# A Mamba-like layer and a routed feed-forward on one core: products of zeros on TensorE, edge corrections on VectorE, convolution banks in a ring of four

## The chip, the cores and the metric

The kernel runs on one core of one Trainium2 chip. A core has TensorE (PE, matrix products), VectorE (DVE), ScalarE (ACT), GpSimd (POOL) and SyncE (SP, which here only issues DMAs). The engines run their own instruction streams and meet at semaphores. The metric is the device time of one execution in microseconds. The profiler's span, from the first to the last instruction, is about 3 us shorter.

## The reference, cut to what matters

The input x has 32 sequences of 256 tokens with 128 features, all float32. A projection to 512 channels is followed on the first 256 by a causal depthwise convolution of 4 taps, a Silu and a linear state space; the other 256 gate its output. Then come a projection back, a layer norm, and a feed-forward with one shared and eight routed experts (ternary weights, the best expert per token).

```python
xp = x @ in_proj_w.T + in_proj_b
x1, x2 = jnp.split(xp, 2, axis=-1)
u = jnp.transpose(x1, (0, 2, 1))
u = conv_general_dilated(u, conv_w, window_strides=(1,), padding=[(D_CONV - 1, 0)], feature_group_count=D_INNER)
u = silu(jnp.transpose(u + conv_b[None, :, None], (0, 2, 1)))
def step(h, u_t):
    h = dA * h + dB * u_t[..., None]
    return h, jnp.einsum('bdn,dn->bd', h, C_param)
x_gated = ys * silu(x2)
x = layernorm(x + x_gated @ out_proj_w.T + out_proj_b)
...
x = layernorm(x + shared_out + routed_out)
```

The input bias in_proj_b enters before the convolution. Where the window reaches before the start of a sequence there is padding, not bias. The kernel adds the bias's share of all four taps to the convolution's bias (tap_bias) and subtracts what is too much in the first three tokens of each sequence: these are the edge corrections.

## The kernel before, in words

**Convolution.** The 8192 tokens are 16 blocks of 512, two sequences each; channels lie on the partitions in two halves (h = 1 first, then h = 0). TensorE computes a half of a block in one PSUM bank in one of two ways. The plain way (L386) is one product with the projection's weights; ScalarE then scales it by the last and by the first tap (L610, L614, in last_and_first_tap), VectorE adds the two middle taps (L821), GpSimd adds the rest (L1307), and ScalarE applies Silu (L627). The full way (L380) is four products with weights that have a tap multiplied in, shifted against each other, and one small product (L382) that sets the first three tokens right; then Silu reads the bank. Half 1 always goes the plain way, half 0 the full way from block 2 on (FULL = 2).

**The full way's weights.** ScalarE scales the natural weights by the taps (L594, w_scaled). TensorE turns them (turn_taps, L355, four transposes into bank 7) and turns the edge column (edge_pad, L357, into bank 6). ScalarE copies both out (keep_taps, L602 and L603), and the first full product waits for these copies (taps_c). GpSimd makes the edge terms: partial products (L1286), a running sum over the taps (L1290), tap_bias (L1293), edge_pad (L1296), and the first three tokens of the tmp tiles of two blocks (L1299). The semaphore edges counts 16 steps before, and turn_taps waits for all of them.

**Order and buffers.** Every engine's order is written out by hand; an engine that waits holds up all that stands behind it. Before, the banks of the convolution are a ring of three pairs (AR, banks 0 to 5), so block k waits until block k-3 has been read. The rings of acc (three) and x (four) stay as they are. VectorE's spread (L846) transposes the result of Silu in 32x32 tiles for the state space, and between these its tables (L800 to L846) make the state space's matrices, which SP moves into place by DMA.

**State space.** It begins when the 32 transposes are done (a_tr): TensorE makes the states' inputs (chunk_states, L401), VectorE scans them (L862), TensorE makes outputs (L419, then L430, which waits for the scan of its pair). From the third pair on VectorE also prepares the expert weights (prepare_weights, L892 first), whose loads SP issues on a_tr as well (L315, L317). Then follow the gate and projection (L462, L480, L482), the routing, and the experts (L540 to L557) with row-wise scatters by GpSimd (L1363, L1380).

## Time and profile before

| | us |
|---|---|
| median of 3 runs | 406.37 (405.18 to 410.02) |
| the profiled execution's own time | 409.91 |
| its span | 406.9 |

| engine | busy us | share of the span |
|---|---|---|
| TensorE, products | 355.6 | 87% |
| TensorE, weight loads | 267.0 | 66% |
| VectorE | 302.3 | 74% |
| ScalarE | 236.7 | 58% |
| GpSimd | 203.5 | 50% |

The page gives busy time per engine, 40 slices of the span, and the chain of work that ended last. The shares are averages over stages: opening (0 to 14 us), convolution (to 81), state space (to 141), gate and projection with the routing (to about 265), experts (to 387), and the last scatters.
### The profile page before, as it was taken

How to read it: one execution, taken by the hardware profiler on the slowest of the kernel's cores; microseconds unless marked ns; L12 is line 12 of the kernel's file. 1: busy time of each engine (PE TensorE's matmuls, PEld its weight loads, DVE VectorE, ACT ScalarE, POOL GpSimd, SP SyncE). 2: the span in 40 equal slices, each digit the busy share in tenths (PEclk: the TensorE clock that was granted, in tenths of full speed). 3: DMA queues.
4: the chain of work that ended last, by engine and by line, in shares of the span. 5: the costliest groups of instructions: out<-in, count | busy, mean ns of one | idle time of the engine just before them, and what ended most of it. 6: DMA issues, size and time to landing. Idle time of an engine off the chain costs nothing.

```text
span 406.9 us, 8333 instructions
## 1 busy us (share of the span) xinstructions
PE 355.6 (87%) x2672; PEld 267.0 (66%) x2672; DVE 302.3 (74%) x1044; ACT 236.7 (58%) x465; POOL 203.5 (50%) x228
## 2 busy tenths in 40 slices
PE   3799999979999989998985976899999999999900
PEld 1344444434444467785764866799999999999900
DVE  7878976647788798889585844877877777888850
ACT  5699565445555569787555526345566565567520
POOL 5723232322100002153888887777777744546771
PEclk9999999989999999999988888999999999999975
DMA  5106582076430021111221241234233222221110
GB/s 154 52 26 106 123 158 55 0 240 219 178 142 3 0 80 53 53 52 58 68 68 52 56 107 55 67 81 104 68 99 97 89 67 73 74 60 41 52 52 19
DMA packets 46971, 32.58 MB, mean 80 GB/s; under 512 B 26721, under 2 KB 39777, under 8 KB 46929
## 3 DMA queue, kind: packets, MB, share of 16 engines
q1 hardware_dynamic: 41168, 18.01, 18.8%
q0 software_dynamic: 5184, 13.78, 9.4%
q8 instruction: 21, 0.34, 0.4%
q10 hardware_dynamic: 576, 0.27, 0.3%
q14 instruction: 22, 0.17, 0.1%
HBM read 16.16 MB, written 13.77 MB: 74 GB/s over the span
## 4 chain that ended last, share of the span: by engine, by line
PE 70%; POOL 13%; DVE 8%; issue 4%; ACT 1%; DMA 1%; SPq 0%; POOLq 0%; DVEq 0%; ACTq 0%
PE bank L380 11%; PE bank L543 8%; PE bank L554 7%; PE bank L557 7%; PE bank L540 7%; POOL sorted_rows L1363 7%; PE bank L401 6%; PE bank L419 5%; PE bank L386 4%; PE bank L462 4%; PE bank L430 4%; PE bank L482 3%; POOL kk L1342 2%; PE bank L480 2%; PE bank L513 2%
## 5 line engine op out<-in xcount | busy, mean ns | idle before, releaser
L1380 POOL DMA_INDIRECT out<-u_reg,e_reg x71 | 69.0, 972 | 36.3 <-ACT u_reg L753 23.8
L745 ACT ACTIVATE u_reg<-bank 128x512 f32<-128x512 f32 x71 | 42.4, 598 | 60.2 <-PE bank L543 57.2
L1363 POOL DMA_INDIRECT sorted_rows<-t_reg,slot x64 | 66.4, 1037 | 19.4 <-issue 17.8
L380 PE MATMUL bank<-work,late 128*128 128x512 f32 (+3 forms) x112 | 50.1, 590 | 0.0
L1342 POOL TENSOR_TENSOR kk<-var_a,half_neg 128x4 f32<-128x4 f32 x16 | 16.5, 1031 | 64.6 <-DVE var_a L1120 64.4
L543 PE MATMUL bank<-u_reg 128*128 128x128 f32 x284 | 45.6, 284 | 2.1 <-DVE u_reg L1154 2.1
L540 PE MATMUL bank<-u_reg 128*128 128x128 f32 x284 | 44.3, 279 | 2.0 <-ACT t_reg L691 2.0
L1307 POOL TENSOR_TENSOR work<-work 128x512 f32<-128x512 f32 x18 | 23.0, 1276 | 45.0 <-DVE work L821 44.9
L554 PE MATMUL bank<-u_reg 128*128 128x128 f32 x284 | 43.4, 275 | 0.0
L557 PE MATMUL bank<-u_reg 128*128 128x128 f32 x284 | 43.3, 275 | 0.0
L482 PE MATMUL bank<-w_ext,work 128*128 128x136 f32 x256 | 42.8, 293 | 0.0
L1183 DVE SCALAR_TENSOR_TENSOR u_reg<-e_reg,bank 128x128 f32<-128x128 f32 x71 | 24.5, 346 | 24.0 <-PE bank L557 22.5
L543 PEld LDWEIGHTS bank<-u_reg 128*128 128x128 f32 x284 | 38.5, 197 | 2.8 <-DVE u_reg L1154 2.7
L540 PEld LDWEIGHTS bank<-u_reg 128*128 128x128 f32 x284 | 38.5, 196 | 2.2 <-issue 2.1
L380 PEld LDWEIGHTS bank<-work,late 128*128 128x128 f32 x112 | 21.4, 191 | 26.9 <-issue 26.2
L554 PEld LDWEIGHTS bank<-u_reg 128*128 128x128 f32 x284 | 37.5, 192 | 0.2 <-issue 0.2
L557 PEld LDWEIGHTS bank<-u_reg 128*128 128x128 f32 x284 | 37.4, 192 | 0.0
L482 PEld LDWEIGHTS bank<-w_ext,work 128*128 128x128 f32 x256 | 37.1, 203 | 0.0
L1154 DVE COPY u_reg<-u_reg 128x512 f32 x71 | 31.2, 442 | 7.9 <-issue 6.7
L753 ACT ACTIVATE u_reg<-u_reg,late 128x128 f32<-128x128 f32 x71 | 33.1, 485 | 4.8 <-DVE late L1228 4.8
L480 PE MATMUL bank<-x_ext,e_reg 128*128 128x136 f32 x128 | 27.4, 297 | 9.1 <-DVE work L949 5.2
L821 DVE SCALAR_TENSOR_TENSOR work<-bank,small,work 128x510 f32<-128x510 f32 (+1 forms) x36 | 26.4, 736 | 11.6 <-ACT work L614 10.9
(207 smaller groups left out, 723.1 us busy)
## 6 DMA issues: line engine op xcount, KB each, us to landing
work<-xT SPq DMA_DIRECT2D x32, 256.0 KB, 2.7
sorted_rows<-o_reg POOLq DMA_DIRECT2D x6, 786.0 KB, 4.1
e_reg<-sorted_rows SPq DMA_DIRECT2D x71, 65.5 KB, 2.2
out<-u_reg,e_reg POOLq DMA_INDIRECT x71, 2.2
t_reg<-t_reg SPq DMA_DIRECT2D x8, 128.0 KB, 3.1
work<-ew SPq DMA_DIRECT2D x8, 128.0 KB, 3.0
t_reg<-ew SPq DMA_DIRECT2D x1, 1024.0 KB, 8.0
sorted_rows<-t_reg,slot POOLq DMA_INDIRECT x64, 2.4
```

Of the source, the lines that this page charges most:

```text
L380: mm(tap_columns(at, tap), w_taps[:, tap * P:(tap + 1) * P], seen_columns(xT_sb[k % XR], tap), start=(tap == 3), stop=False)
L480: mm(out_tile(k, j), xb[k % 3][:, cols], x_ext[:, :], start=True, stop=False)
L482: last = mm(out_tile(k, j), yT[k % 3][h][:, cols], w_ext[:, h, :], start=False, stop=(h == NH - 1))
L540: mm(bank[2 + j % 3][:, h * P:(h + 1) * P], w1T[:, h * P:(h + 1) * P], moving, start=True, stop=True)
L543: last = mm(bank[2 + j % 3][:, FF + h * P:FF + (h + 1) * P], ws[j % WS][:, 0, h * P:(h + 1) * P], moving, start=True, stop=True)
L554: mm(bank[D_BANK[j]][:, 0:DM], hs[j % 4][:, h * P:(h + 1) * P], w2T[:, h * P:(h + 1) * P], start=(h == 0), stop=(h == FH - 1))
L557: last = mm(bank[D_BANK[j]][:, DM:2 * DM], hs[j % 4][:, FF + h * P:FF + (h + 1) * P], ws[j % WS][:, 1, h * P:(h + 1) * P], start=(h == 0), ...
L745: af(hs[j % 4], bank[2 + j % 3][:, :], ACT.Silu).then_inc(S["d_act"], 1)
L753: af(yt[j % YR], fb[j % FR], ACT.Identity, bias=norm[n % NRING][:, 4, m:m + 1], scale=norm[n % NRING][:, 2, m:m + 1]).then_inc(S["d_y"], 1)
L1154: v.tensor_copy(ws[j % WS], routed[:, :, bass.ds(at, FF)]).then_inc(S["d_w"], 1)
L1363: g.indirect_dma_start(sorted_rows, bass.IndirectOffsetOnAxis(ap=slot[:, t:t + 1], axis=0), z_rows[:, t, :], None).then_inc(S[f"scat{b}"], 16)
L1380: g.indirect_dma_start(out, bass.IndirectOffsetOnAxis(ap=zs[j % ZN][:, DM:DM + 1].bitcast(I32), axis=0), yt[j % YR], None).then_inc(S[f"d_ ...
```

## The change

GpSimd first clears a 128x128 tile. TensorE multiplies it by itself, 4 products of 512 columns into bank 0, before it waits for the parameters and x; 2 more such products stand between the convolution and the state space, into the same bank. The edge terms move to VectorE, between the power tables and the products made of them, as a scan and a few small operations; edges now counts 8 steps, and turn_taps waits for 5. The taps are turned before block 2 and no longer before block 1. The banks of the convolution are a ring of four pairs (BR), all eight banks. ScalarE evacuates both halves of blocks 0 and 1 before it copies the turned taps.

The diff, in the order TensorE, ScalarE, VectorE, GpSimd:

```diff
+BR = 4
...
-        edge = late[:, 1280:1288].rearrange("p (k h) -> p k h", h=NH)
-        tap_part = late[:, 1288:1296].rearrange("p (h k) -> p h k", h=NH)
+        edge = late[:, 1280:1288]
+        tap_part = late[:, 1288:1296]
+        tap_lead = late[:, 1296:1304]
+        before_zero = [bass.AP(late[:, :].tensor, 1280 + TAPS - 2, dims) for dims in (
+            [[2048, P], [-1, TAPS - 1]], [[2048, P], [TAPS, NH], [0, BB], [-1, TAPS - 1]])]
+        warm = late[:, 1304:1432]
...
+            def keep_warm(n, to):
+                for m in range(n):
+                    mm(bank[to][:, :], warm, warm.rearrange("p (a m) -> p a m", a=1).broadcast_to([P, 4, P]), start=True, stop=True)
+
+            pe.wait_ge(S["warm_in"], 1)
+            keep_warm(4, 0)
             pe.wait_ge(S["params_in"], 16 * NPAR)
             pe.wait_ge(S["consts"], 8)
...
-                pe.wait_ge(S["edges"], EDGES)
+                pe.wait_ge(S["edges"], 5)
                 nc.tensor.transpose(bank[6][:, 0:P], edge_pad, ident[:, :]).then_inc(S["taps_t"], 1)
...
-                if k == 1:
+                if k == FULL:
                     turn_taps()
                 pe.wait_ge(S[f"xT_in{k % XR}"], 16 * (k // XR + 1))
                 for h in HALF_ORDER:
-                    at = bank[2 * (k % AR) + h]
-                    if k >= AR:
-                        if full(k - AR, h):
-                            pe.wait_ge(S["a_silu"], NH * (k - AR) + 1)
+                    at = bank[2 * (k % BR) + h]
+                    if k >= BR:
+                        if full(k - BR, h):
+                            pe.wait_ge(S["a_silu"], NH * (k - BR) + 1)
                         else:
-                            pe.wait_ge(S["a_conv"], 2 * n_part(k - AR, h))
+                            pe.wait_ge(S["a_conv"], 2 * n_part(k - BR, h))
...
+            pe.wait_ge(S["a_silu"], NH * (NBLK - BR + 1))
+            keep_warm(2, 0)
             pe.wait_ge(S["a_tr"], NH * NBLK)
...
-            for h in HALF_ORDER:
-                last_and_first_tap(0, h)
+            for k in range(FULL):
+                for h in HALF_ORDER:
+                    last_and_first_tap(k, h)
             keep_taps()
             act.wait_ge(S["consts"], 8)
             for k in range(NBLK):
-                if k + 1 < NBLK:
-                    for h in HALF_ORDER:
-                        if not full(k + 1, h):
-                            last_and_first_tap(k + 1, h)
+                if FULL <= k + 1 < NBLK:
+                    last_and_first_tap(k + 1, 1)
...
+            v.tensor_tensor(tap_part.rearrange("p (h k) -> p h k", h=NH), conv_w_sb,
+                            in_b_sb[:, 0:NH].rearrange("p (h a) -> p h a", a=1).broadcast_to([P, NH, TAPS]),
+                            ALU.mult).then_inc(S["edges"], 1)
+            dve.wait_ge(S["edges"], 3)
+            v.tensor_tensor_scan(edge, tap_lead, tap_part, 0.0, ALU.mult, ALU.add).then_inc(S["edges"], 1)
+            dve.wait_ge(S["edges"], 4)
+            v.tensor_scalar(edge_pad[:, 0:TAPS - 1], before_zero[0], -1.0, None, ALU.mult).then_inc(S["edges"], 1)
+            for r in range(2):
+                pair = work[:, (6176, 2048)[r]:(6176, 2048)[r] + NH * BLK].rearrange("p (h b t) -> p h b t", h=NH, b=BB)
+                v.tensor_scalar(pair[:, :, :, 0:TAPS - 1], before_zero[1], -1.0, None, ALU.mult).then_inc(S["edges"], 1)
+            v.tensor_tensor(tap_bias, conv_b_sb, edge.rearrange("p (h k) -> p h k", h=NH)[:, :, TAPS - 1], ALU.add)\
+                .then_inc(S["edges"], 1)
             dve.wait_ge(S["tb_act"], 3)
...
+            g.memset(warm, 0.0).then_inc(S["warm_in"], 1)
+            g.memset(edge_pad, 0.0).then_inc(S["edges"], 1)
+            g.memset(tap_lead, 1.0).then_inc(S["warm"], 1)
+            pool.wait_ge(S["warm"], 1)
+            g.memset(tap_lead.rearrange("p (h k) -> p h k", h=NH)[:, :, 0:1], 0.0).then_inc(S["edges"], 1)
...
-            g.memset(edge_pad, 0.0).then_inc(S["edges"], 1)
-            pool.wait_ge(S["params_in"], 16 * NPAR)
-            pool.wait_ge(S["consts"], 8)
-            g.tensor_tensor(tap_part, conv_w_sb, in_b_sb[:, 0:NH].rearrange("p (h a) -> p h a", a=1).broadcast_to([P, NH, TAPS]),
-                            ALU.mult).then_inc(S["edges"], 1)
-            for tap in range(TAPS):
-                pool.wait_ge(S["edges"], 2 + tap)
-                g.tensor_tensor(edge[:, tap, :], edge[:, tap - 1, :] if tap else zero.broadcast_to([P, NH]), tap_part[:, :, tap],
-                                ALU.subtract).then_inc(S["edges"], 1)
-            pool.wait_ge(S["edges"], 2 + TAPS)
-            g.tensor_tensor(tap_bias, conv_b_sb, edge[:, TAPS - 1, :], ALU.subtract).then_inc(S["edges"], 1)
-            for t in range(TAPS - 1):
-                tap = TAPS - 2 - t
-                g.tensor_tensor(edge_pad[:, t:t + 1], edge[:, tap, 0:1], zero, ALU.add).then_inc(S["edges"], 1)
...
-EDGES = 3 + TAPS + 3 * (TAPS - 1)
+EDGES = 8
```

Where AR stood in the bank's index on ScalarE and VectorE, BR stands now.

TensorE's order at the opening; work is x's ring, late holds the turned taps and small constants. Before:

```order
L386 MATMUL bank<-work,w_in 128x512 [waits xT_in0,consts,params_in]
L386 MATMUL bank<-work,w_in 128x512
L355 MATMUL bank<-ident,u_reg 128x128 [waits taps_s]
L355 MATMUL bank<-ident,u_reg 128x128 x3
L357 MATMUL bank<-ident,late 128x128 [waits edges]
L386 MATMUL bank<-work,w_in 128x512 [waits xT_in1]
L386 MATMUL bank<-work,w_in 128x512
L386 MATMUL bank<-work,w_in 128x512 [waits xT_in2]
L380 MATMUL bank<-work,late 128x512 [waits taps_c]
```

Now (L357 is the product of zeros, L398 the plain one, L367 and L369 the transposes, L392 the full ones):

```order
L357 MATMUL bank<-late 128x512 [waits warm_in]
L357 MATMUL bank<-late 128x512 x3
L398 MATMUL bank<-work,w_in 128x512 [waits xT_in0,consts,params_in]
L398 MATMUL bank<-work,w_in 128x512
L398 MATMUL bank<-work,w_in 128x512 [waits xT_in1]
L398 MATMUL bank<-work,w_in 128x512
L367 MATMUL bank<-ident,u_reg 128x128 [waits taps_s]
L367 MATMUL bank<-ident,u_reg 128x128 x3
L369 MATMUL bank<-ident,late 128x128 [waits edges]
L398 MATMUL bank<-work,w_in 128x512 [waits xT_in2]
L392 MATMUL bank<-work,late 128x512 [waits taps_c]
```

The five transposes moved behind block 1's two products, and four products stand in front of all.

ScalarE's order behind its two exponentials. Before (L610 and L614 the evacuations, L602 and L603 the copies of the taps, L590 the clearing of a table):

```order
L610 ACTIVATE work<-bank,small 128x512 [waits a_x1]
L614 ACTIVATE work<-bank,small 128x2x253
L610 ACTIVATE work<-bank,small 128x512 [waits a_x1]
L614 ACTIVATE work<-bank,small 128x2x253
L602 ACTIVATE late<-bank 128x512 [waits taps_t]
L603 ACTIVATE late<-bank 128x128
L610 ACTIVATE work<-bank,small 128x512 [waits a_x1,consts]
L614 ACTIVATE work<-bank,small 128x2x253
L610 ACTIVATE work<-bank,small 128x512 [waits a_x1]
L614 ACTIVATE work<-bank,small 128x2x253
L590 ACTIVATE t_reg<-small 128x2048
```

Now (L624 and L628, L616 and L617, L604):

```order
L624 ACTIVATE work<-bank,small 128x512 [waits a_x1]
L628 ACTIVATE work<-bank,small 128x2x253
L624 ACTIVATE work<-bank,small 128x512 [waits a_x1]
L628 ACTIVATE work<-bank,small 128x2x253
L624 ACTIVATE work<-bank,small 128x512 [waits a_x1]
L628 ACTIVATE work<-bank,small 128x2x253
L624 ACTIVATE work<-bank,small 128x512 [waits a_x1]
L628 ACTIVATE work<-bank,small 128x2x253
L616 ACTIVATE late<-bank 128x512 [waits taps_t]
L617 ACTIVATE late<-bank 128x128
L604 ACTIVATE t_reg<-small 128x2048 [waits consts]
```

The two copies moved behind the four evacuations of block 1.

TensorE's order at the seam between convolution (L382 or L394 last) and state space (L401 or L415). Before:

```order
L382 MATMUL bank<-ident,late 128x2x3
L401 MATMUL bank<-u_reg,e_reg 32x256 [waits tb_place_leave,a_tr,tb_place_enter,tb_place_toep]
L401 MATMUL bank<-u_reg,e_reg 32x256 x11
L419 MATMUL bank<-u_reg,t_reg 64x256 x8
L401 MATMUL bank<-u_reg,e_reg 32x256 x8
```

Now:

```order
L394 MATMUL bank<-ident,late 128x2x3
L357 MATMUL bank<-late 128x512 [waits tb_place_leave,a_silu,tb_place_enter,tb_place_toep]
L357 MATMUL bank<-late 128x512
L415 MATMUL bank<-u_reg,e_reg 32x256 [waits a_tr]
L415 MATMUL bank<-u_reg,e_reg 32x256 x11
L433 MATMUL bank<-u_reg,t_reg 64x256 x8
L415 MATMUL bank<-u_reg,e_reg 32x256 x8
```

Two products of zeros stand at the seam, and the wait for the last transposes (a_tr) stands behind them.

## Rows read from the trace of the kernel before

**Rows 1.** the page's chain of waits, share of the span by engine
```profile
PE 70%; POOL 13%; DVE 8%; issue 4%; ACT 1%; DMA 1%; SPq 0%; POOLq 0%; DVEq 0%; ACTq 0%
```

**Rows 2.** timeline of the opening: start us, us, engine, line, operation, tiles
```profile
1.04 0.21 POOL L1272 MEMSET ident<- 128x128 f32 x1
...
1.65 3.47 DVE L780 MEMSET e_reg<- 128x4096 f32 x1 [1.65 <-PEq L1445]
...
6.07 0.19 DVE L785 TENSOR_TENSOR u_reg<-u_reg 128x32 f32<-128x32 f32 x1 [0.94 <-ACT u_reg L587]
...
6.67 3.75 PE L386 MATMUL bank<-work,w_in 128*128 128x512 f32 x4 [6.67 <-DMA work<-xT]
...
7.64 1.22 DVE L801 TENSOR_TENSOR u_reg<-u_reg 128x1024 f32<-128x1024 f32 x1
...
9.85 0.67 ACT L610 ACTIVATE work<-bank,small 128x512 f32<-128x512 f32 x1
...
10.22 1.06 PE L355 MATMUL bank<-ident,u_reg 128*128 128x128 f32 x4
...
10.98 0.69 ACT L610 ACTIVATE work<-bank,small 128x512 f32<-128x512 f32 x1
...
13.03 2.96 DVE L821 SCALAR_TENSOR_TENSOR work<-bank,small,work 128x510 f32<-128x510 f32 x4
...
14.13 0.48 PE L357 MATMUL bank<-ident,late 128*128 128x128 f32 x1 [2.85 <-POOL work L1299]
...
14.64 0.60 ACT L602 ACTIVATE late<-bank 128x512 f32<-128x512 f32 x1 [2.40 <-PE bank L357]
...
15.13 0.27 ACT L603 ACTIVATE late<-bank 128x128 f32<-128x128 f32 x1
...
19.21 1.91 ACT L590 ACTIVATE t_reg<-small 128x2048 f32<-128x2048 f32 x1
```

**Rows 3.** chain in order of time: start us, us, what
```profile
14.61 4.76 PE bank L386 x6
19.36 3.41 PE bank L380 x8
...
23.86 3.41 PE bank L380 x8
...
102.37 1.27 PE bank L401 x16
```

**Rows 4.** stretches: window, length, busy us per engine, granted clock, DMA share, GB/s
```profile
14.20:80.00 65.80, 65.80 (x169) 30.85 (x170) 50.57 (x72) 46.99 (x69) 21.70 (x17) 1.00 0.38 76
84.00:141.00 57.00, 57.00 (x777) 26.97 (x774) 41.47 (x78) 29.22 (x63) 7.11 (x25) 0.97 0.38 132
83.86:87.27 3.41, 3.41 (x28) 1.43 (x28) 0.00 (x0) 1.40 (x4) 2.04 (x3) 0.52 0.90 237
206.74:210.15 3.41, 3.41 (x17) 3.41 (x17) 3.30 (x15) 1.06 (x2) 2.80 (x3) 0.52 0.20 59
195.00:265.00 70.00, 54.66 (x336) 47.34 (x335) 46.54 (x214) 32.76 (x69) 57.51 (x49) 0.88 0.26 69
```

**Rows 5.** timeline of TensorE at the seam between convolution and state space
```profile
83.66 3.60 PE L401 MATMUL bank<-u_reg,e_reg 64*32 64x256 f32 x24 [2.33 <-DVE u_reg L846]
87.19 1.37 PE L419 MATMUL bank<-u_reg,t_reg 64*64 64x256 f32 x16
```

**Rows 6.** the page's costly groups, GpSimd's addition: busy, mean ns, idle before
```profile
L1307 POOL TENSOR_TENSOR work<-work 128x512 f32<-128x512 f32 x18 | 23.0, 1276 | 45.0 <-DVE work L821 44.9
```

**Rows 7.** timeline of TensorE, two later idle times (in brackets)
```profile
144.11 1.95 PE L462 MATMUL bank<-work,w_in 128*128 128x512 f32 x4 [1.50 <-ACT work L673]
...
205.65 0.47 PE L480 MATMUL bank<-x_ext,e_reg 128*128 128x136 f32 x2 [1.94 <-ACT t_reg L691]
```

**Rows 8.** timelines of VectorE and TensorE around the fourth scan
```profile
95.17 1.41 DVE L892 TENSOR_REDUCE scales<-work 128x4 f32<-128x512 f32 x2 [0.63 <-DMA work<-ew]
...
100.24 0.99 PE L430 MATMUL bank<-work,o_reg 64*64 64x224 f32 x16
```

More of the change, by code:

```diff
@@ L240, in build @@
         S = {n: sem(n) for n in (
-            "params_in", "params_late", "consts", "tb_act", "tb_dve", "edges", "taps_s", "taps_t", "taps_c", "a_tmp", "a_add", "tb_zero", "tb_zero_dve", "tb_zero_act", "tb_place_toep", "tb_place_enter", "tb_place_leave", "tb_place_decay",
+            "params_in", "params_late", "consts", "tb_act", "tb_dve", "edges", "warm_in", "warm", "taps_s", "taps_t", "taps_c", "a_tmp", "a_add", "tb_zero", "tb_zero_dve", "tb_zero_act", "tb_place_toep", "tb_place_enter", "tb_place_leave", "tb_place_decay",
             "xT_in0", "xT_in1", "xT_in2", "xT_in3", "a_x1", "a_evac", "a_conv", "a_silu", "a_tr",
@@ L609, in last_and_first_tap @@
                 n = n_part(k, h)
-                af(acc[k % AR][h], bank[2 * (k % AR) + h][:, :], ACT.Copy, scale=conv_w_sb[:, h, TAPS - 1:TAPS])\
+                af(acc[k % AR][h], bank[2 * (k % BR) + h][:, :], ACT.Copy, scale=conv_w_sb[:, h, TAPS - 1:TAPS])\
                     .then_inc(S["a_evac"], 1)
@@ L614, in last_and_first_tap @@
                 af(tmp[k % 2][h].rearrange("p (b t) -> p b t", b=BB)[:, :, TAPS - 1:SEQ],
-                   bank[2 * (k % AR) + h][:, :].rearrange("p (b t) -> p b t", b=BB)[:, :, 0:SEQ - TAPS + 1], ACT.Copy,
+                   bank[2 * (k % BR) + h][:, :].rearrange("p (b t) -> p b t", b=BB)[:, :, 0:SEQ - TAPS + 1], ACT.Copy,
                    scale=conv_w_sb[:, h, 0:1]).then_inc(S["a_tmp"], 1)
@@ L626, in silus @@
                         act.wait_ge(S["a_add"], n_part(k, h))
-                    af(acc[k % AR][h], bank[2 * (k % AR) + h][:, :] if full(k, h) else acc[k % AR][h], ACT.Silu,
+                    af(acc[k % AR][h], bank[2 * (k % BR) + h][:, :] if full(k, h) else acc[k % AR][h], ACT.Silu,
                        bias=tap_bias[:, h:h + 1]).then_inc(S["a_silu"], 1)
-            for h in HALF_ORDER:
-                last_and_first_tap(0, h)
+            for k in range(FULL):
+                for h in HALF_ORDER:
+                    last_and_first_tap(k, h)
             keep_taps()
@@ L815, in conv @@
                         av = acc[k % AR][h].rearrange("p (b t) -> p b t", b=BB)
-                        x1 = bank[2 * (k % AR) + h][:, :].rearrange("p (b t) -> p b t", b=BB)
+                        x1 = bank[2 * (k % BR) + h][:, :].rearrange("p (b t) -> p b t", b=BB)
                         for m, tap in enumerate((2, 1)):
@@ L1281, in _ @@
             g.memset(kpad, 0.0).then_inc(S["tb_zero"], 1)
-            g.memset(edge_pad, 0.0).then_inc(S["edges"], 1)
-            pool.wait_ge(S["params_in"], 16 * NPAR)
-            pool.wait_ge(S["consts"], 8)
-            g.tensor_tensor(tap_part, conv_w_sb, in_b_sb[:, 0:NH].rearrange("p (h a) -> p h a", a=1).broadcast_to([P, NH, TAPS]),
-                            ALU.mult).then_inc(S["edges"], 1)
-            for tap in range(TAPS):
-                pool.wait_ge(S["edges"], 2 + tap)
-                g.tensor_tensor(edge[:, tap, :], edge[:, tap - 1, :] if tap else zero.broadcast_to([P, NH]), tap_part[:, :, tap],
-                                ALU.subtract).then_inc(S["edges"], 1)
-            pool.wait_ge(S["edges"], 2 + TAPS)
-            g.tensor_tensor(tap_bias, conv_b_sb, edge[:, TAPS - 1, :], ALU.subtract).then_inc(S["edges"], 1)
-            for t in range(TAPS - 1):
-                tap = TAPS - 2 - t
-                g.tensor_tensor(edge_pad[:, t:t + 1], edge[:, tap, 0:1], zero, ALU.add).then_inc(S["edges"], 1)
-                for r in range(2):
-                    pair = work[:, (6176, 2048)[r]:(6176, 2048)[r] + NH * BLK].rearrange("p (h b t) -> p h b t", h=NH, b=BB)
-                    g.tensor_tensor(pair[:, :, :, t], edge[:, tap, :].rearrange("p (h a) -> p h a", a=1).broadcast_to([P, NH, BB]),
-                                    zero.rearrange("p (h a) -> p h a", a=1).broadcast_to([P, NH, BB]), ALU.add).then_inc(S["edges"], 1)
             pool.wait_ge(S["edges"], EDGES)
```

## The prediction

> **What bounds the kernel now.** I read the shares of the chain of waits first. TensorE holds 70% of it, GpSimd 13%, and VectorE and ScalarE together 9% [rows 1]. So the next question is where TensorE waits or runs slowly, and the chain in order of time answers it for the two places that the change touches. In the opening TensorE stands still for 2.85 us until GpSimd's small edge operations release the transpose at L357, at 14.13 [rows 2]. Six records of L386 then take 4.76 us, 0.79 each, and the first full-tap product stands at 19.36. There eight L380 records take 3.41 us, 0.43 each [rows 3]. A block is then 4.50 us (19.36 to 23.86) [rows 3] and no other engine holds it up, so whatever brings the first full-tap product forward brings the end of the convolution forward by as much.
>
> The seam comes next: TensorE ends at 81.3, waits 2.33 us for VectorE's last transposes and starts the state space at 83.66. Its 24 records there take 3.53 us until L419 (87.19) [rows 5], against 1.27 us for 16 records of the same line later, at 102.37 [rows 3]. The granted clock is 0.52 in that stretch, and from 84 to 141 TensorE is again busy all the time, 57.00 of 57.00 us [rows 4].
>
> **The opening.** The old order of TensorE is two products (block 0), taps turned, edge transposed after GpSimd has done everything, block 1, then block 2. The change moves the turning behind block 1 and asks for 5 edge steps instead of 16. Term by term:
>
> Products of zeros: 4 products are 8 records. They can begin when GpSimd has set the zeros. It now sets a tile of that size from 1.04, in 0.21 us, and the new memset stands ahead of that place. VectorE's first instruction comes at 1.65 though it waits for nothing. So the bounds are 1.0 and 1.7 [rows 2]; I take 1.4. All eight at 0.85 end at 8.2, half at each level at 6.5. The first x lands at 6.67 [rows 2]. I put the first real product at 7.3, a delay of 0.6 us that costs nothing: ScalarE, its reader, is busy with the exponentials until 9.85 [rows 2].
>
> Blocks 0 and 1: 8 records at 0.43 end at 10.7; five transposes (four took 1.06 us at the low clock) end between 11.3 and 12.0. The edge column is no longer late: VectorE reaches its new operations behind the second power product, at 8.86 (7.64 and 1.22 long). A small operation of its kind takes 0.19 us [rows 2], so edge_pad, the third, is there by 9.6, and all seven cost up to 1.3 us; I take 1.0, since four of them wait for no result of the one before. Half 1 of block 2 is 0.85 more: TensorE is through it near 12.4.
>
> Half 0 of block 2 waits for the copies of the turned taps, and these now stand in ScalarE's order behind the evacuations of both halves of blocks 0 and 1. One half costs 1.13 us (9.85 to 10.98). Four halves end at 14.37; the two copies took 0.76 us (14.64 to 15.40) [rows 2], so the product can start at **15.2** instead of 19.36: 4.16 us earlier. If TensorE were cold throughout, ScalarE would be kept waiting a little; that case is a rival below.
>
> What was delayed in exchange: VectorE's tables and the first convolution pass go from 13.03 to 14.0. Its two passes of 0.74 us for the first half and GpSimd's addition of 1.28 us [rows 6] are done by 16.8. ScalarE needs the result for the first Silu, and ahead of that it clears a table for 1.91 us (L590) [rows 2]: not before 17.1. So this is hidden, barely; without that cover it would cost up to 1.0 us on ScalarE, which TensorE meets four blocks later at the earliest. GpSimd's four new memsets (0.21 us or less each) hold back the identity, whose first reader is the turning after 10 us: nothing. The ring of four removes a wait that TensorE did not have (it was never idle in the stretch [rows 4]): nothing by itself; it is what lets banks 6 and 7 hold the taps until block 3.
>
> **The gap this makes.** Between 12.4 and 15.2 TensorE has nothing to do: 2.8 us, with bounds 2.3 and 3.0. Will it be cold afterwards? The nearest rows are idle times of 2.33 us [rows 5] and 1.94 us [rows 7]: behind each the granted clock is 0.52 for 3.4 us [rows 4]. Behind 1.50 us, four records of 128x512 take 1.95 us, the high level [rows 7]. So I count half of 3.41 us, 1.7 us, as given back in block 2. Gain of the opening: 4.16 - 1.70 = **2.46 us**. The Trainium skill (TensorE: Matmul & The Clock Gate, the table of what matters for your kernels) advises against idle gaps of more than about 3 us between bursts of products. By that rule the 2.8 us would be harmless and the opening would gain 4.16; the trace disagrees at 1.94 us already.
>
> **The seam.** Two more products of zeros, 4 records of 0.43, run from the end of the convolution for 1.7 us. That leaves 0.6 us of the 2.33 idle, well under the 1.50 behind which the clock held [rows 7]. The state space's 24 records then cost 24 x 1.27/16 = 1.90 instead of 3.53: **1.63 us**. Bounds 0 (clock falls anyway) and 1.7. The zeros use bank 0, whose last reader is block 12's Silu, long past. Behind it, VectorE's first scan starts 1.6 us earlier too, because it waits for the same records, and L430 keeps its distance to it.
>
> What is late next: VectorE already waits for the expert weights, 0.63 us before 95.17 [rows 8]. Their transfers start on the same event as the state space, so relative to it they do not get earlier, and the wait grows to 2.3 us. The fourth scan stands behind it: it still starts 13.0 us after the state space's start (95.17 and the reductions' 1.41) and ends at 14.2, with 1.2 us for a scan; TensorE's fourth L430 asks for it at 16.6 before (100.24) and 14.95 now [rows 8]. So 0.75 us of slack is left and I cost this at nothing.
>
> **Sum.** 2.46 + 1.63 = 4.1 us. The profiled execution took 409.91 us with a span of 406.9, so it would be 405.8 with a span of 402.8. That run lies 3.5 us above the median of the three shown, 406.37; against the median the forecast is **402.3 us**.
>
> **Rivals.**
> A. *The clock survives the gap* (or the gap is shorter than 1.9 us). For it: 1.50 us did no harm, and 2.8 may fall luckily. Against: both longer idle times. Gain 4.16 + 1.63 = 5.8: 400.6 us. Chance 0.17. The rule of the skill's page named above gives this time.
> B. *The zeros do nothing for the clock*: the change doesn't do what it says. No row has a product of zeros. Then they end at 8.2 and blocks 0 and 1 run at 0.85 a record to 15.0, the turning ends at 16.2, the copies at 17.0; from 17.1 block 2 is as before. Gain 2.2 and nothing at the seam: 404.2 us. Chance 0.10.
> C. *The weights hold up the fourth scan*: a wait in place of the one removed. The DMA stretch is crowded (share 0.90 at 83.86 [rows 4]); from 0.75 us of later landing it decides, and it can take all of the 1.63. Time 403.9 us. Chance 0.07.
> D. *Slower*: between 195 and 265 TensorE waits again and again and its mean granted clock is 0.88 [rows 4]. Everything there moves, so idle times fall differently against the clock. Each further cold stretch of 3.4 us costs 1.7 us if fully busy. It decides from 4.1/1.7 = 2.4 stretches more than now; with three, 407.4 us. For it: idle times of 1 to 2 us stand there. Against: it can as well go the other way, and the idle times are set by the same work as before. Chance 0.06.
>
> The forecast has 0.55; 0.05 is left for what I have not seen. Without D the bounds reach from 400.6 to 404.2; the three runs shown spread from 405.18 to 410.02, so the median has about 1.3 us of its own. Range 399.2 to 405.6. Two per cent is 8.1 us, about what a measurement of this kernel can tell from no change. More than that needs A and at least one cold stretch less in the router's part: 0.06. Slower by it needs seven more than now: 0.02. The rest, 0.92, is within 2%.
>
> **What the new profile would show.** Right: a TensorE record of L357 before 2 us; first real product between 6.7 and 8.2 with records of 0.43; ScalarE's copies at 14.4; first full-tap product near 15.2 with 0.85 us records and 0.43 later; end of convolution near 79.0 (81.33 before); the state space's first 24 records in 1.9 us. Wrong: full-tap records of 0.43 at once (A), 0.85 before 12 us (B), an idle time before the fourth L430 (C). Most of all, an idle time of TensorE between 16 and 77 us would break the sum, since it says that another engine carries the convolution.

## The result

Over 20 runs each, the changed kernel takes a median of 405.88 us (403.60 to 408.25) and the kernel before 408.96 us (405.18 to 410.90). The ratio is 0.9935, with a 95% interval of 0.9911 to 0.9959; it is not the quotient of the two medians, which is 0.9925. It is faster, by 3.1 us between the medians and by 2.7 us by the ratio, where 4.1 were forecast. The forecast time of 402.3 us and its range, up to 405.6, lie below what was measured. One run below, 410.51 us in no_seam_zeros, came in a slower state of the chip, and the ratio of that kernel leaves it out.

| | us |
|---|---|
| this kernel, median of 20 runs | 405.88 |
| the profiled execution's own time | 407.82 |
| its span | 405.2 |

The chain of waits, share of the span by engine, answers to [rows 1]: GpSimd lost 3 points and issue 1, ScalarE and VectorE gained 2 each.

```profile
PE 70%; POOL 10%; DVE 10%; issue 3%; ACT 3%; DMA 1%; SPq 0%; POOLq 0%; ACTq 0%; DVEq 0%
```

The timeline of the opening, as in [rows 2] (start, length, engine, line, operation, tiles; in brackets the idle time ahead of it and what ended it):

```profile
0.99 5.14 PE L357 MATMUL bank<-late 128*128 128x512 f32 x8 [0.99 <-POOL late L1293]
...
6.20 0.20 ACT L600 ACTIVATE u_reg<-small 128x2 f32<-128x2 f32 x1 [2.31 <-DMA u_reg<-in_w_nat]
...
6.98 3.67 PE L398 MATMUL bank<-work,w_in 128*128 128x512 f32 x8 [0.86 <-DMA work<-xT]
...
9.34 0.16 DVE L815 TENSOR_TENSOR late<-small 128x8 f32<-128x8 f32 x1
...
9.74 0.17 DVE L821 TENSOR_SCALAR late<-late 128x3 f32<-128x3 f32 x1
...
10.42 0.67 ACT L624 ACTIVATE work<-bank,small 128x512 f32<-128x512 f32 x1
10.49 0.60 PE L367 MATMUL bank<-ident,u_reg 128*128 128x128 f32 x4
...
11.04 1.02 PE L398 MATMUL bank<-work,w_in 128*128 128x512 f32 x2
...
14.96 0.65 ACT L616 ACTIVATE late<-bank 128x512 f32<-128x512 f32 x1
15.44 0.34 ACT L617 ACTIVATE late<-bank 128x128 f32<-128x128 f32 x1
15.60 1.98 ACT L604 ACTIVATE t_reg<-small 128x2048 f32<-128x2048 f32 x1
...
15.83 6.23 PE L392 MATMUL bank<-work,late 128*128 128x512 f32 x8 [3.76 <-ACT late L617]
...
21.89 0.28 PE L394 MATMUL bank<-ident,late 128*128 128x6 f32 x2
```

The reader is to see four things. The products of zeros (L357) start at 0.99, and eight records take 5.14 us: at 0.43 each it would be 3.4, at 0.85 it would be 6.8, so the clock rose among them. Blocks 0 and 1 then run at the high level, 3.67 us for eight records. The edge terms on VectorE are done by 10 us. But everything that hangs on the parameters is 0.57 us late in this execution (6.20 against 5.63), ScalarE's copies end at 15.78, and TensorE has stood idle for 3.76 us when the first full-tap product starts. Its eight records take 6.06 us (15.83 to 21.89) where they took 3.4.

Stretches of the same trace, as in [rows 4] (window, length, busy us of PE, PEld, DVE, ACT and POOL with counts, granted clock, DMA share, GB/s):

```profile
14.40:15.80 1.40, 0.00 (x0) 0.00 (x0) 1.36 (x3) 1.40 (x5) 0.00 (x0) 0.50 0.00 0
15.83:21.00 5.17, 5.17 (x6) 2.19 (x7) 5.07 (x8) 5.14 (x6) 4.68 (x4) 0.50 0.00 0
22.00:80.50 58.50, 58.50 (x160) 27.60 (x158) 45.12 (x63) 37.48 (x57) 17.10 (x14) 1.00 0.42 81
82.85:85.26 2.41, 2.41 (x24) 0.90 (x24) 0.00 (x0) 1.74 (x4) 2.02 (x3) 1.00 0.78 240
```

The clock stands at 0.50 from the idle time until 21.0. After that TensorE is never idle up to the end of the convolution, 58.50 of 58.50 us: no other engine has become the bound.

TensorE at the seam, as in [rows 5]:

```profile
80.47 1.96 PE L357 MATMUL bank<-late 128*128 128x512 f32 x4
82.85 2.49 PE L415 MATMUL bank<-u_reg,e_reg 64*32 64x256 f32 x24 [0.42 <-DVE u_reg L871]
85.26 1.38 PE L433 MATMUL bank<-u_reg,t_reg 64*64 64x256 f32 x16
```

The zeros run from 80.47, 0.42 us of idle time is left, and the clock stays at 1.00. The 24 records of L415 take 2.41 us until L433, against 3.53. That is 1.12 us less and not 1.63.

VectorE and then TensorE around the fourth scan, as in [rows 8]:

```profile
92.70 1.41 DVE L917 TENSOR_REDUCE scales<-work 128x4 f32<-128x512 f32 x2
94.72 1.22 DVE L887 TENSOR_TENSOR_SCAN work<-work,bank 128x512 f32<-128x512 f32 x1 [0.61 <-PE bank L415]
```

```profile
98.31 0.99 PE L444 MATMUL bank<-work,o_reg 64*64 64x224 f32 x16
```

The wait for the expert weights did not grow to the 2.3 us that the prediction had: here the weights landed 9.85 us after the state space's start or earlier, and not 11.5. It is not the change that removed it. Over the traces the wait comes and goes (0.63 us in the trace before, none in before_again, 0.61 in seam_alone, 0.46 in taps_early).

### The profile page after: what moved, and what is told of

Same layout as the page of the kernel before. It is cut to its first block, busy times and chain, and to the rows that moved or that the text cites. A ratio compares the mean times of both kernels' runs of the same rounds, so it can differ in the third digit from the quotient of the medians.

```text
span 405.2 us, 8348 instructions
## 1 busy us (share of the span) xinstructions
PE 357.6 (88%) x2684; PEld 266.0 (66%) x2684; DVE 303.4 (75%) x1050; ACT 236.2 (58%) x465; POOL 196.0 (48%) x216
## 4 chain that ended last, share of the span: by engine, by line
PE 70%; POOL 10%; DVE 10%; issue 3%; ACT 3%; DMA 1%; SPq 0%; POOLq 0%; ACTq 0%; DVEq 0%
PE bank L392 12%; PE bank L557 8%; PE bank L568 7%; PE bank L571 7%; PE bank L554 7%; POOL sorted_rows L1375 7%; PE bank L415 5%; PE bank L433 5%; PE bank L476 4%; PE bank L444 4%; PE bank L496 3%; PE bank L398 3%; POOL kk L1354 2%; PE bank L494 2%; PE bank L527 2%
## 5 line engine op out<-in xcount | busy, mean ns | idle before, releaser
L392 PE MATMUL bank<-work,late 128*128 128x512 f32 (+3 forms) x112 | 52.7, 615 | 3.8 <-ACT late L617 3.8
L392 PEld LDWEIGHTS bank<-work,late 128*128 128x128 f32 x112 | 22.1, 199 | 32.4 <-issue 27.8
L496 PE MATMUL bank<-w_ext,work 128*128 128x136 f32 x256 | 41.8, 288 | 0.0
L496 PEld LDWEIGHTS bank<-w_ext,work 128*128 128x128 f32 x256 | 36.2, 199 | 0.0
L494 PE MATMUL bank<-x_ext,e_reg 128*128 128x136 f32 x128 | 27.1, 295 | 10.2 <-DVE work L974 5.1
```

Source lines behind the costliest of these rows:

```text
L392: mm(tap_columns(at, tap), w_taps[:, tap * P:(tap + 1) * P], seen_columns(xT_sb[k % XR], tap), start=(tap == 3), stop=False)
L494: mm(out_tile(k, j), xb[k % 3][:, cols], x_ext[:, :], start=True, stop=False)
L496: last = mm(out_tile(k, j), yT[k % 3][h][:, cols], w_ext[:, h, :], start=False, stop=(h == NH - 1))
```

## Experiments

All times are medians in us; kernels with one letter ran on one chip, beside the kernel before.

| kernel | chip | time | before | ratio (95%) |
|---|---|---|---|---|
| before_again | A | 409.42 | 408.91 | 1.0016 (0.9988 to 1.0043) |
| gap4 | A | 404.68 | 408.91 | 0.9899 (0.9859 to 0.9940) |
| no_open_zeros | A | 404.28 | 408.91 | 0.9892 (0.9851 to 0.9932) |
| no_seam_zeros | A | 405.69 | 408.91 | 0.9906 (0.9876 to 0.9936) |
| after_again | B | 405.58 | 408.32 | 0.9939 (0.9909 to 0.9970) |
| taps_early_no_open | B | 403.37 | 408.32 | 0.9883 (0.9848 to 0.9918) |
| edges_on_gpsimd | B | 404.81 | 408.32 | 0.9912 (0.9881 to 0.9944) |
| no_zeros | B | 405.53 | 408.32 | 0.9931 (0.9905 to 0.9956) |
| seam_alone | C | 408.21 | 408.40 | 0.9995 (0.9965 to 1.0025) |
| no_open_again | C | 403.84 | 408.40 | 0.9899 (0.9864 to 0.9934) |
| ring3_no_open | C | 404.35 | 408.40 | 0.9907 (0.9873 to 0.9942) |
| taps_early | C | 402.26 | 408.40 | 0.9864 (0.9828 to 0.9901) |
| taps_early_no_seam | D | 402.97 | 408.87 | 0.9863 (0.9832 to 0.9893) |
| taps_early_again | D | 401.89 | 408.87 | 0.9844 (0.9814 to 0.9875) |

Theory 1 says that the idle time which the change makes ahead of its first full-tap product costs part of the gain, through the clock. Theory 2 says that something other than idle time makes that product late and slow, and theory 3 that products of zeros do not count for the clock. A further rival is that the zeros are what makes the opening fast.

### The kernels themselves once more

> The kernel before, unchanged, for a second trace of its opening and for the spread of its spans. All theories: ratio 1.000 within 0.25%. If the landing of the parameters varies from run to run by itself, ScalarE's first activation stands elsewhere than at 5.63 us; if it is fixed by the program, at 5.6 again. Theory 1: the granted clock of the runs goes in steps of 0.004, a cold stretch of 3.4 us more or less, and the span with it by 1.5 to 2 us.

> The changed kernel, unchanged, on the same chip as the three next to it. Ratio 0.9935 within 0.3% by all theories. Theory 1 (the idle time ahead of the first full-tap product lets the clock fall): spans near 403.6 where one cold stretch of 3.4 us follows it, near 405.3 where two do, and never the 402 of the kernels that have no such idle time.

The spans come in groups. The 12 runs of after_again have spans of 401.6 to 402.0 (four), 403.2 to 404.3 (seven) and 405.1 (one). The expectation that 402 would never be seen was wrong. The 20 runs of the result fall into the same groups: 401.2 and 401.5 (two), 402.9 to 403.8 (fourteen), 405.2 to 405.5 (four). after_again's profiled execution is one of the fastest group, and in TensorE's timeline nothing fell:

```profile
11.35 1.02 PE L398 MATMUL bank<-work,w_in 128*128 128x512 f32 x2
15.19 3.68 PE L392 MATMUL bank<-work,late 128*128 128x512 f32 x8 [2.82 <-ACT late L617]
```

The idle time is 2.82 us here, with the parameters there at 5.58, and the eight records behind it take 3.5 us. So the same opening has three outcomes in its traces: no cold stretch, that is, none at the low level of the clock (state space from 79.66), one of 3.4 us (from 81.33, in the trace of no_seam_zeros, idle time 3.18), or 6.8 us (from 82.85, idle time 3.76). The parameters' landing moves by itself: ScalarE's first activation stands at 5.24 to 5.63 us in every other trace, with or without zeros; 6.20 is an outlier.

The kernel before varies too. TensorE in before_again:

```profile
13.95 0.34 PE L357 MATMUL bank<-ident,late 128*128 128x128 f32 x1 [2.77 <-POOL work L1299]
14.12 4.44 PE L386 MATMUL bank<-work,w_in 128*128 128x512 f32 x6
18.39 1.02 PE L380 MATMUL bank<-work,late 128*128 128x512 f32 x2
```

```profile
11.50:14.80 3.30, 0.85 (x3) 0.56 (x4) 3.26 (x5) 1.04 (x2) 2.68 (x9) 1.00 0.21 71
14.90:18.20 3.30, 3.30 (x5) 1.35 (x4) 2.33 (x4) 2.59 (x6) 2.15 (x2) 0.50 0.03 6
```

The first full-tap product stands at 18.39 here, and at 18.32 in seam_alone, which leaves TensorE's order in the opening as it was; in the trace that the prediction used it stands at 19.20 in TensorE's timeline and at 19.36 in the chain. The clock's course differs. In before_again it was already high at 11.5 and low again from 14.9, behind the idle time of 2.77 us; seam_alone shows the same behind 2.40 us. In the trace before, all records up to 18.67 us have the length of the low level.

### The idle time ahead of the first full-tap product

gap4 fills it:

```diff
                         if k == FULL:
+                            keep_warm(4, 4)
                             pe.wait_ge(S["taps_c"], 2)
```

> The changed kernel with four more products of zeros (into bank 4, the bank that half 0 of block 2 is about to write) between half 1 and half 0 of block 2. Theory 1, the clock: the 3.76 us in which TensorE stands still in front of the first full-tap product let the clock fall, and the 3.4 to 6.8 us at the low level behind them give back 1.7 to 2.7 us. Then the idle time is under 0.5 us here, the eight full-tap records of block 2 take 3.4 us instead of 6.06, and the kernel is 1.7 to 2.7 us faster than the changed kernel: a ratio to the kernel before of 0.987 to 0.989. Theory 2, the product starts late and runs slowly for a reason other than idle time (ScalarE's copies, which are no earlier here; the banks): 0.993 as for the change, records of 0.85 us still there. Theory 3, products of zeros do not count for the clock: also 0.993, with a fall of the clock although TensorE is busy.

```profile
0.99 6.21 PE L357 MATMUL bank<-late 128*128 128x512 f32 x8 [0.99 <-POOL late L1294]
7.04 3.60 PE L399 MATMUL bank<-work,w_in 128*128 128x512 f32 x8
...
11.02 1.02 PE L399 MATMUL bank<-work,w_in 128*128 128x512 f32 x2
11.88 3.60 PE L357 MATMUL bank<-late 128*128 128x512 f32 x8
15.31 3.58 PE L393 MATMUL bank<-work,late 128*128 128x512 f32 x8
18.73 0.28 PE L395 MATMUL bank<-ident,late 128*128 128x6 f32 x2
```

The product starts at 15.31, no earlier than before, and its eight records take 3.42 us. The spans of the six runs are 401.6 to 402.7. It is 0.9 to 1.2 us faster than the changed kernel (405.58 and 405.88, on other chips, with overlapping intervals), less than the 1.7 to 2.7 expected; a part of that is that some runs of the changed kernel lose nothing. Theory 2 and theory 3 fall by this trace: ScalarE's copies are no earlier, the product is as late as before and fast, and what kept the clock up was products of zeros.

no_open_zeros, and no_open_again with the same edit:

```diff
             pe.wait_ge(S["warm_in"], 1)
-            keep_warm(4, 0)
```

> The changed kernel without its four products of zeros at the start (those at the seam stay). Theory 1: blocks 0 and 1 run at 0.85 us a record from 6.7 to about 13.5, the turning ends near 14.6, half 1 of block 2 near 16 and the first full-tap product starts near 16.3, but there is no idle time ahead of it and so no fall of the clock. So the opening comes out level with the changed kernel or up to 1.5 us faster: ratio 0.990 to 0.994. Theory of the change, the zeros are what makes the opening fast: 2 to 3 us slower than the changed kernel, 0.998 to 1.001. It also tells whether the parameters' landing (5.63 us before, 6.20 with the change) has to do with the products of zeros: 5.6 here if so, 6.2 if not.

> The changed kernel without its products of zeros at the start, a second time, on another occasion: 404.3 again, ratio 0.989 to 0.991, and spans of 401.5 to 403 without the groups near 403.6 and 405.3 that the changed kernel has. If the difference of 1.3 us to the changed kernel was chance, 0.9935 to 0.994.

```profile
6.56 5.38 PE L397 MATMUL bank<-work,w_in 128*128 128x512 f32 x8 [6.56 <-DMA work<-xT]
...
12.32 1.02 PE L397 MATMUL bank<-work,w_in 128*128 128x512 f32 x2
15.12 3.68 PE L391 MATMUL bank<-work,late 128*128 128x512 f32 x8 [1.77 <-ACT late L616]
```

Eight records take 5.22 us instead of 3.5, TensorE is through half 1 of block 2 1.3 us later than in gap4, and the full-tap product starts at 15.12 all the same: ScalarE sets that moment. TensorE's idle time shrinks to 1.77 us, behind which the clock did not fall, and to 0.60 us in no_open_again, with the product at 15.39. The spans of the twelve runs are 401.5 to 403.0; of the 32 runs of the changed kernel eight have 403.0 or less. So **in the order that the change has, its products of zeros at the start cost 1.3 to 2.0 us** (404.28 and 403.84 against 405.58 and 405.88, each on another chip): they make TensorE early for an engine that is not, and behind the wait that they lengthen the clock fell in two traces of three.

### The seam

```diff
             pe.wait_ge(S["a_silu"], NH * (NBLK - BR + 1))
-            keep_warm(2, 0)
```

This is no_seam_zeros. no_zeros also lacks the zeros at the start, and taps_early_no_seam is the same edit on top of taps_early (below). seam_alone adds keep_warm(2, 2), the wait for its bank and the clearing of the zeros' tile to the kernel before, at the same place.

> The changed kernel without its two products of zeros at the seam. Theory 1: the state space's first 24 records take 3.5 us again instead of 2.4, so it is 1.1 us slower than the changed kernel, ratio 0.996. By the prediction's price 1.6 us, ratio 0.9975. If the seam's zeros do nothing: 0.9935.

> The changed kernel without any product of zeros. If an idle time of 2.33 us at the seam lets the clock fall in every run, it is 1.1 us slower than the kernel that lacks only the zeros at the start (404.28): 405.4, ratio 0.9920. If it does in some runs only, as the one trace without the seam's zeros suggests (no fall there), 404.3 to 405.4, with spans in two groups 1.1 us apart.

> The kernel before with the two products of zeros at the seam and nothing else of the change (GpSimd clears their tile behind its constants). Traces so far: 24 records of the state space take 3.5 us where the clock has fallen and 2.4 where not, whatever stands at the seam; an idle time of 2.33 us let it fall in three traces of four. So 0.8 to 1.1 us faster than the kernel before, ratio 0.9975 within 0.3%, and 2.4 us for the 24 records. By the prediction's price 1.63 us, 0.996. If the seam's zeros do nothing, 1.000.

> The kernel with early copies of the taps and products of zeros at the start (402.26 before), without the two products of zeros at the seam. If the clock falls in the 2.33 us there in every run: 1.1 us slower than the same kernel with them on the same chip. If it falls in some runs only, or part of the 1.1 us is lost again in the waits behind 195 us: 0 to 0.8 us slower. By the prediction's price: 1.6 us slower.

TensorE at the seam of no_seam_zeros:

```profile
81.33 2.47 PE L414 MATMUL bank<-u_reg,e_reg 64*32 64x256 f32 x24 [2.33 <-DVE u_reg L870]
83.73 0.51 PE L432 MATMUL bank<-u_reg,t_reg 64*64 64x256 f32 x4
```

and of no_zeros:

```profile
80.44 3.44 PE L412 MATMUL bank<-u_reg,e_reg 64*32 64x256 f32 x24 [2.33 <-DVE u_reg L868]
83.81 0.65 PE L430 MATMUL bank<-u_reg,t_reg 64*64 64x256 f32 x4
```

The idle time is 2.33 us in both; the first goes on at the high level (2.40 us to L432) and the second does not (3.37 us to L430). It fell in four traces of five: before, before_again, no_zeros, taps_early_no_seam. Where it falls the price is 1.1 us: the 24 records and the 16 of the next line together take 4.80 to 4.84 us, and 3.70 to 3.73 where it holds. (In taps_early_no_seam the fall comes 1.1 us after the state space's start.)

The times bear this out only in part. Without the seam's zeros the kernel is 1.08 us slower on chip D (402.97 against 401.89, intervals overlapping) and 1.25 us slower across chips (no_zeros against no_open_zeros). But seam_alone gained only 0.2 us on the kernel before, and no_seam_zeros, at 405.69, is not slower than the changed kernel at all (405.58 and 405.88; by its ratio, 0.9906 against 0.9939 and 0.9935, it is even faster, with intervals that overlap). Its one trace is the one in which the clock held in spite of 2.33 us. So 1.1 us is the price that the traces show when the clock falls; what the seam's zeros are worth to the median is somewhere between nothing and that.

### What else the change holds

edges_on_gpsimd gives GpSimd its old edge operations back and has no zeros at the start:

```diff
-                pe.wait_ge(S["edges"], 5)
+                pe.wait_ge(S["edges"], EDGES)
...
-EDGES = 8
+EDGES = 3 + TAPS + 3 * (TAPS - 1)
```

> The changed kernel without products of zeros at the start, and the edge terms on GpSimd as in the kernel before (turn_taps waits for all 16 steps). The prediction counted the move to VectorE as what takes 4 us of waiting out of the opening. Theory 1 says that the new order alone does it: GpSimd's steps end near 14, the edge is turned at 14.1, ScalarE's copies could not start before 14.2 anyway, and the first full-tap product stands at 15.1 to 15.5: level with the same kernel with VectorE's edges (404.28), ratio 0.989 to 0.991. If the move itself carries the gain: 2 to 3 us slower, 0.995 to 0.998.

404.81 against 404.28 and 403.84 for the same kernel with VectorE's edges: 0.5 to 1.0 us, with intervals that overlap. Rows of GpSimd, TensorE and ScalarE:

```profile
13.66 0.35 POOL L1312 TENSOR_TENSOR work<-late,small 128x4 f32<-128x4 f32 x2
```

```profile
14.07 0.33 PE L368 MATMUL bank<-ident,late 128*128 128x128 f32 x1
...
15.70 3.68 PE L391 MATMUL bank<-work,late 128*128 128x512 f32 x8 [0.44 <-ACT late L616]
```

```profile
12.58 0.69 ACT L623 ACTIVATE work<-bank,small 128x512 f32<-128x512 f32 x1 [0.42 <-PE bank L397]
...
14.88 0.60 ACT L615 ACTIVATE late<-bank 128x512 f32<-128x512 f32 x1
```

GpSimd's steps end at 14.0, TensorE turns the edge at 14.07 and is through half 1 at 15.26. The full-tap product stands at 15.70, 0.3 to 0.6 us later than in no_open_zeros and no_open_again, but no_zeros, with VectorE's edges, has it at 15.87. ScalarE's copies start at 14.88 without a wait for the edge; what held ScalarE was 0.42 us for block 1's product at 12.58. So this trace gives the move nothing. The wait of 2.85 us in [rows 2] was removed by the order (taps turned behind block 1). That holds with ScalarE's late copies; in taps_early below, whose copies start at 11.92, edge terms that end at 14.0 would come too late, which no run tests.

ring3_no_open has no zeros at the start, sets BR = 3 and puts the zeros at the seam into bank 2:

> The same without products of zeros at the start, and the convolution's banks a ring of three as before (banks 0 to 5; the turned taps have banks 6 and 7 to themselves). TensorE never waited for a bank in the trace before. Level with the ring of four, 404.3, ratio 0.989 to 0.991. Rival: with the first full-tap product 4 us earlier, block 3's half waits for VectorE's first passes (a_conv, near 17 and 18.5) and block 5's for ScalarE's Silu; then idle times of TensorE of 0.5 to 2 us between 19 and 35 us, and 0.993.

404.35 against 403.84 on the same chip, intervals overlapping. In its trace the first full-tap product starts at 15.47, and from there to the end of the convolution TensorE never idles, so no product waited for a bank. The fourth pair of banks carries nothing in this version; with the copies earlier it was not tried.

### A version that is faster than the changed kernel

If ScalarE sets the moment, its order is what to change. taps_early copies the taps between the two blocks' evacuations:

```diff
-            for k in range(FULL):
-                for h in HALF_ORDER:
-                    last_and_first_tap(k, h)
+            for h in HALF_ORDER:
+                last_and_first_tap(0, h)
             keep_taps()
+            for h in HALF_ORDER:
+                last_and_first_tap(1, h)
```

> The changed kernel without its products of zeros at the start, and ScalarE copies the turned taps behind the evacuations of block 0, ahead of those of block 1. Theory 1: the copies no longer wait for 2.27 us of evacuations; TensorE has turned the taps and done half 1 of block 2 by 13.2, the copies are done by 13.5, so the first full-tap product starts near 13.5 with almost no idle time ahead of it and at the high level. 1.6 us faster than the same kernel with late copies (404.28): near 402.7, ratio 0.985. Rival: ScalarE, busy without a pause until 35 us, carries the first blocks, and what is gained at the start is lost in front of block 4 to 6: ratio 0.989 as with late copies, with idle times of TensorE between 20 and 40 us.

> The changed kernel, with its products of zeros at the start, and ScalarE's copies of the taps behind block 0's evacuations. TensorE is through half 1 of block 2 by 12.1 to 12.4 and the copies are done by 13.3, so about 1.1 us of idle time is left. Theory 1, zeros at the start cost only by the idle time that they make: 1.1 us is short enough, the first full-tap product stands near 13.3, level with or 0.3 us better than the kernel without zeros (403.4), ratio 0.987 to 0.989. Rival, the zeros cost by themselves (by holding up x, the parameters or the clock): 1.3 us slower than that, 0.9915.

> The kernel with early copies of the taps and products of zeros at the start and at the seam, a second time beside the one without the seam's: ratio 0.9864 within 0.3%, first full-tap product near 12.8, 24 records of the state space in 2.4 us.

The timeline of taps_early:

```profile
11.07 1.02 PE L398 MATMUL bank<-work,w_in 128*128 128x512 f32 x2
...
11.92 0.61 ACT L616 ACTIVATE late<-bank 128x512 f32<-128x512 f32 x1
12.39 0.30 ACT L617 ACTIVATE late<-bank 128x128 f32<-128x128 f32 x1
...
12.75 3.68 PE L392 MATMUL bank<-work,late 128*128 128x512 f32 x8 [0.66 <-ACT late L617]
```

The copies start 3.0 us earlier than in the change's profile, or 2.3 to 2.4 us earlier than in the three traces of that order with the parameters on time (14.20 to 14.33). The idle time is 0.66 us, and the product stands at 12.75. The two products of zeros at the seam stay. The median is 402.26, and 401.89 the second time: ratios 0.9864 and 0.9844 to the kernel before, with intervals that lie below those of the changed kernel. Without zeros at the start, 403.37: TensorE, cold, is then later than ScalarE (13.70). Here the zeros at the start earn 1.1 to 1.5 us, across chips, and the state space starts 0.9 to 1.1 us earlier with them (77.06 to 77.23 against 78.17). They are worth their place only once nothing waits behind them. TensorE is busy for the whole of 16.4 to 75.8, so ScalarE, which is busy without a pause at first, does not give it back.

## Why the prediction was wrong

**The mechanism was right, but for the rule on idle times at the end of this section.** The full-tap product starts where ScalarE's copies end. It was put at 15.2; the traces with the change's order and the zeros at the start have 15.83, 15.19, 15.06 and 15.31. The idle time was put at 2.8 (bounds 2.3 and 3.0); it is 2.82 and 3.18 with the parameters on time (after_again, no_seam_zeros) and 3.76 in the profiled execution, so it is above the upper bound in two traces of three. The convolution's end follows, no other engine took over, and the zeros count for the clock. Rival B is refuted, and its price was wrong as well: the prediction put the product at 17.1 without the zeros' help, and the kernels without zeros at the start have it at 15.12 to 15.87. Rival C's long wait did not come.

**The step that failed first: the sum set against the median.** By the sum's own reckoning, against the profiled execution, the time was 405.8. The prediction then moved it down to 402.3 because the three runs shown had a median of 406.37. With twenty runs that median is 408.96. The profiled execution's 409.91 lies 0.95 us above it, inside the spread, and the three runs were a low draw. Three runs that spread over 4.8 us did not bear a shift of 3.5, and the range reached only 3.3 us above the centre. Of the 3.6 us between the forecast and the measured median, 2.6 are this step, and 1.0 is the gain (4.1 forecast, 3.1 measured), whose two terms follow.

**The opening, 2.46 us forecast, about 1.8 in the traces.** Its start point, 19.36, was one draw: 18.39 and 18.32 in the two other traces of that opening. From T0, the start of the state space, 83.66, 82.85 and 82.70 before and 82.85, 81.33 and 79.66 with the change, the mean gain is 1.8 us, from three traces each that spread over 1.0 and 3.2 us. "So I count 1.7 us as given back" took the middle one of three outcomes (0, 1.7 and 2.65 us) as the only one. Rival A, 0.17, was the outcome in six of the 32 runs of the changed kernel, if the fastest group of spans is read so; the time it named, 400.6 us, was set against the same low median, and those runs took 403.5 to 403.9 us.

**The seam, 1.63 us forecast, 1.1 in the traces.** "24 x 1.27/16" priced the first 24 records by a row of 16 in which products of two row groups alternate (half_states of two pairs side by side), so that four records start within 0.03 us of each other, and the next four 0.29 us later. The first 8 of the 24 have no partner in the program's order: in the trace before and with the change the 24 start in eight groups, four of four records and four of two, and 24/4 would be six. All 24 take 2.41 us at the high level, and taking the clock away costs 1.1 us.

So 1.8 and 1.1 make 2.9 us, within what was measured (2.7 to 3.1). That the sum fits is in part luck, since it goes by means of three traces. The split rests on the traces: seam_alone, which has the seam's part by itself, won 0.2 us with an interval from -1.0 to 1.4, and no_seam_zeros lost nothing.

**The clock rule.** The prediction took the clock to fall behind every idle time from 1.9 us on. The runs do not agree: 2.82 us did no harm once, while 2.40, 2.77, 3.18 and 3.76 did, 2.33 did in four traces of five, and 1.93 to 1.96 did in six traces of sixteen, in the trace before and not in that of the change, at the same place of the program (idle ahead of L480 and L494). In these traces the length alone does not decide it between 1.9 and 2.8 us. The Trainium skill (TensorE: Matmul & The Clock Gate, the table of what matters for your kernels) names about 3 us as the idle gap to stay under; the two idle times above it, and the one of 2.82, agree with that, and the falls behind 1.94, 2.33, 2.40 and 2.77 do not.

**Rival D** had some truth on a small scale: from the first gate product after the state space to the end it takes 262.6 to 264.0 us over the sixteen traces, without a visible relation to the edit. taps_early_no_open won 1.5 us at 137.5 against gap4 and kept 0.2 at the end of its trace. What moves there, between 240 and 256 us, was not tried.

## What to carry to other kernels

Before an engine is kept warm or started early, find which engine sets the moment that it waits for: here the same four products cost 1.3 to 2.0 us while ScalarE was late and earned 1.1 to 1.5 us once its order was mended. Set a forecast against the profiled execution's own time or against many runs, not against the median of three. Where an outcome hangs on the clock, take a second trace or give each outcome its own chance, since one trace is one draw. And price a group of records by a row with the same neighbours, not only by the same line and shape.

## What the runs showed of the hardware

- GpSimd's smallest operations take 0.2 us by themselves and 1.1 to 1.2 us while VectorE works through a product of two 128x1024 tiles; each then ends just behind VectorE's. Rows of the kernel before:

```profile
5.96 0.20 POOL L1290 TENSOR_TENSOR late<-small,late 128x2 f32<-128x2 f32 x1
...
9.98 1.22 DVE L804 TENSOR_TENSOR u_reg<-u_reg 128x1024 f32<-128x1024 f32 x1
...
10.08 1.17 POOL L1296 TENSOR_TENSOR late<-late,small 128x1 f32<-128x1 f32 x1
...
13.14 0.19 POOL L1296 TENSOR_TENSOR late<-late,small 128x1 f32<-128x1 f32 x1
```

  An operation of that kind takes 0.16 us on VectorE (L815 above). In the kernel before this is what spreads 16 small steps out until 14 us.
- Products of zeros raise the clock as others do: by the length of the records it rises at 3.9 to 7.2 us in the seven traces that have them at the start (first at 0.99), and at 10.0 to 13.0 in the six others of the changed kernel's order.
- Between the first rise of the clock and the experts' end, the cold stretches of these sixteen traces lasted 3.4 or 6.8 us. The spans of the changed kernel lie in three groups, near 401.6, 403.5 and 405.3 us.
